# Where the second norm's moments, fc2 and the transposes of the second norm stand in a Swin block's unit loop

**Profiler page.** How to read it: one execution, slowest core, us unless ns; L and a number is a source line. 1 busy time by engine, 2 the same in 40 slices (tenths; PEclk the granted TensorE clock), 3 DMA queues, 4 the chain that set the end, 5 groups by cost and what they waited for, 6 DMA issues and landing times.

```text
span 4405.6 us, 200936 instructions
## 1 busy us (share of the span) xinstructions
PE 4148.5 (94%) x88985; PEld 3129.1 (71%) x88985; DVE 3755.1 (85%) x8676; ACT 3023.9 (69%) x4390; POOL 2704.0 (61%) x3362
## 2 busy tenths in 40 slices
PE   3999999999999999999999999999999999999999
PEld 0677777777777777777777777777777777777777
DVE  3788888888888888888888888888888888888886
ACT  0667767777777767767767766776776776766765
POOL 0665665665665666666666666666666666666665
PEclk9999999999999999999999999999999999999999
DMA  2001101101101101101101101011011011011011
GB/s 57 14 25 29 29 25 29 29 25 29 28 25 29 29 25 29 29 25 28 29 25 29 28 26 29 25 29 29 25 28 29 25 29 27 26 29 27 26 29 28
DMA packets 50679, 121.97 MB, mean 28 GB/s; under 512 B 19194, under 2 KB 20314, under 8 KB 49450
## 3 DMA queue, kind: packets, MB, share of 16 engines
q1 hardware_dynamic: 45586, 107.88, 9.1%
q10 hardware_dynamic: 4234, 1.22, 0.1%
HBM read 57.36 MB, written 51.69 MB: 25 GB/s over the span
## 4 chain that ended last, share of the span: by engine, by line
PE 78%; ACT 9%; DVE 7%; issue 5%; ACTq 1%; POOL 0%; DMA 0%; DVEq 0%; POOLq 0%
PE GB L916 19%; PE GB L908 11%; PE AT L874 9%; PE GB L819 9%; DVE probs L659 6%; PE GB L829 6%; PE GB L899 5%; PE PV L888 5%; PE AT L851 4%; ACT probs L537 4%; PE AT L870 4%; PE AT L862 3%; ACT L544 3%; PE GB L812 2%; ACT gT L544 2%
## 5 line engine op out<-in xcount | busy, mean ns | idle before, releaser
L439 POOL TENSOR_SCALAR xn<-X,moments,rstd 112x128 f32<-112x128 f32 x1813 | 1413.5, 794 | 27.7 <-POOL rstd L432 27.7
L537 ACT ACTIVATE probs<-probs 113x784 f32<-113x784 f32 x1024 | 877.8, 857 | 508.2 <-DVE probs L659 496.1
L659 DVE TENSOR_TENSOR probs<-AT,bias 113x784 f32<-113x784 f32 x1024 | 948.5, 967 | 319.2 <-PE AT L874 319.2
L668 DVE TENSOR_REDUCE mneg<-AT 113x16 bf16<-113x784 f32 x1028 | 945.3, 961 | 119.0 <-PE AT L862 90.7
L424 POOL TENSOR_TENSOR divided<-by_query,inv 128x112 f32<-128x112 f32 x1026 | 367.8, 380 | 956.4 <-DVE inv L695 944.8
L916 PE MATMUL GB<-w,gT 128*112 128x128 f32 x7280 | 859.7, 276 | 1.1 <-issue 0.6
L908 PE MATMUL GB<-h2T,w 128*128 128x448 f32 (+1 forms) x2080 | 785.5, 511 | 55.1 <-ACT gT L544 52.3
L916 PEld LDWEIGHTS GB<-w,gT 128*112 128x112 f32 x7280 | 808.7, 177 | 17.8 <-issue 1.6
L432 POOL TENSOR_TENSOR rstd<-vareps,minus_half 112x7 f32<-112x7 f32 x259 | 388.8, 1501 | 690.1 <-DVE vareps L652 676.3
L908 PEld LDWEIGHTS GB<-h2T,w 128*128 128x128 f32 x2080 | 363.4, 189 | 332.7 <-ACT gT L544 168.6
L544 ACT ACTIVATE gT<-GB,bias 128x448 f32<-128x448 f32 (+1 forms) x1040 | 574.7, 587 | 23.0 <-PE GB L908 3.3
(11 more groups left out here) (62 smaller groups left out, 5168.0 us busy)
## 6 DMA issues: line engine op xcount, KB each, us to landing
X<-in_x SPq DMA_DIRECT2D x262, 112.0 KB
out_dram<-X SPq DMA_DIRECT2D x256, 112.0 KB
X<-in_x SPq DMA_DIRECT2D x262, 84.0 KB
out_dram<-X SPq DMA_DIRECT2D x256, 84.0 KB
first_hot<-k_hot SPq DMA_DIRECT2D x2, 1200.5 KB
vb<-k_hot SPq DMA_DIRECT2D x2, 384.5 KB
w<-in_L_conv_fc_w ACTq DMA_DIRECT2D x2, 256.0 KB
bias_scratch<-vb SPq DMA_DIRECT2D x2, 150.1 KB, 2.8
```

The source lines that it names most:

```text
L439: last = pool.tensor_scalar(dst[:, t, :], src[:, t, :], moments[i][:, t, 0:1], rstd[i][:, t:t + 1], ALU.subtract, ALU.mult)
L537: nc.scalar.activation(tile, tile, ACT.Exp).then_inc(probs_ready, 1)
L659: dve.tensor_tensor(probs[g % 2][0:ROWS_USED, strips, cols].rearrange("p r (w c) -> p r w c", c=PAIR), AT[0:ROWS_USED, strips, cols].rearr ...
L668: dve.tensor_reduce(mneg[g % 2][:, 2 * p:2 * p + 2, 0:2 * GW], AT[0:ROWS_USED, 2 * p:2 * p + 2, 0:SLOT].rearrange("p r (a k) -> p r a k", ...
```

**Timings so far.**

| | before |
|---|---|
| median of 3 runs (lowest to highest) | 4409.82 us (4409.44 to 4412.24) |
| the profiled execution, its time / its span | 4407.51 us / 4405.6 us |
| TensorE matmul busy | 4148.5 us, 94% |
| VectorE busy | 3755.1 us, 85% |
| ScalarE busy | 3023.9 us, 69% |
| GpSimd busy | 2704.0 us, 61% |
| granted TensorE clock | 0.999 of full speed |
| chain that ended last | PE 78%, ACT 9%, DVE 7%, issue 5% |

**Task.**

```python
shortcut = x
h = _layernorm(x, norm1_g, norm1_b)
h = jnp.roll(h, shift=(-SS, -SS), axis=(1, 2))
hw = h.reshape(B, H // WS, WS, W // WS, WS, C).transpose(0, 1, 3, 2, 4, 5).reshape(-1, N, C)
qkv = hw @ qkv_w + qkv_b
...
attn = jnp.einsum('bhnd,bhmd->bhnm', q * SCALE, k)
attn = attn + bias[None]
attn = attn.reshape(B, NW, NH, N, N) + MASK[None, :, None]
attn = jax.nn.softmax(attn.reshape(-1, NH, N, N), axis=-1)
ow = jnp.einsum('bhnm,bhmd->bhnd', attn, v)
...
ow = ow @ proj_w + proj_b
...
x = shortcut + h
xt = x.reshape(B, H * W, C)
m = _layernorm(xt, norm2_g, norm2_b)
m = jax.nn.gelu(m @ fc1_w + fc1_b, approximate=False)
m = m @ fc2_w + fc2_b
xt = xt + m
return xt.reshape(B, H, W, C)
```

**Modification.** Four things are moved; no arithmetic is changed. On VectorE the second norm's moments (seven aggregations and one addition) leave step 1, where they stood right behind the statistics, and stand behind step 2's maxima. On TensorE fc2's first half (16 matmuls) is cut 8 and 8 around step 2's maximum pass, where all 16 stood ahead of it, and 2 of the 12 matmuls of fc2's second half go ahead of step 3's maximum pass, where all stood behind it. The second norm is signalled after four slots and after seven, and the transposes of each half wait for their own signal. On GpSimd the last two slots of the second norm come behind the division of step 3's heads.

```diff
@@ normalise (GpSimd)
-                if slots[-1] == WS - 1:
+                if slots[-1] == WS - 1 or i == 1 and slots[-1] == HALVES[0] - 1:
                     last.then_inc(normed[i], 1)
@@ add_fc2_bias
-                pool.wait_ge(normed[1], n)
+                pool.wait_ge(normed[1], 2 * n)
@@ GpSimd, the unit loop
                     add_proj_bias(nxt, n1)
+                    divide_heads(group + 2)
                     inverse_deviation(1, n2)
-                    divide_heads(group + 2)
-                    normalise(1, X2[past], xn2, n2, range(WS))
+                    normalise(1, X2[past], xn2, n2, range(HALVES[0]))
+                    normalise(1, X2[past], xn2, n2, range(HALVES[0], HALVES[0] + 1))
                     divide_heads(group + 3)
+                    normalise(1, X2[past], xn2, n2, range(HALVES[0] + 1, WS))
                     add_fc2_bias(past, n2)
@@ VectorE
-            def layernorm_stats(i, src, n):
+            def layernorm_stats(i, src):
 
                 for t in range(WS):
                     last = dve.bn_stats(stats[i][:, t, :], src[:, t, :])
                 last.then_inc(stats_done[i], 1)
+
+            def layernorm_moments(i, n):
+
                 wait_apart(dve, stats_done[i], n)
@@ VectorE, the unit loop
                         maxima((g + 2) % GROUPS, group + 2)
+                        if g == 2:
+                            layernorm_moments(1, u4 + (j + 1))
                         turn_back((g - 1) % GROUPS, group, oT[(j if g else j - 1) % 2])
...
                         if g == 1:
-                            layernorm_stats(1, X2[past], u4 + (j + 1))
+                            layernorm_stats(1, X2[past])
@@ TensorE
-            def turn_rows(s, key):
+            def turn_rows(s, key, normed_halves):
 
                 for half, x in enumerate("ab"):
+                    pe.wait_ge(normed[1], normed_halves + half)
...
-            def fc2(s, key, half):
-                wait_all_read(pe, s, [(*key, f"H{4 * half + c}") for c in range(4)])
-                bank, full = wait_bank(pe, s, (*key, "F" + "ab"[half]))
...
+            def fc2(s, key, half, first, end):
+
+                b, n = used(s, (*key, "F" + "ab"[half]))
+                if first == 0:
+                    wait_all_read(pe, s, [(*key, f"H{4 * half + c}") for c in range(4)])
+                    wait_bank(pe, s, (*key, "F" + "ab"[half]))
+                for i, c in [divmod(m, 4) for m in range(first, end)]:
+                    last = mm(GB[b][0:TOK, i * C:(i + 1) * C], gT[half][:, c, i * TOK:(i + 1) * TOK],
+                              w2[:, c, :], start=(c == 0), stop=(c == 3))
+                if end == 4 * HALVES[half]:
+                    last.then_inc(gb_full[b], 1)
@@ TensorE, the unit loop
                         if g == 2:
-                            fc2(s, (j,), 0)
+                            fc2(s, (j,), 0, 0, 8)
                             wait_all_read(pe, s, [(j, x) for x in ("Qa", "Qb", "Ka", "Kb")])
                         if g == 3:
                             pe.wait_ge(normed[0], s * UNITS + (j + 3))
                             turn_windows(s, (j, "T1"))
+                            fc2(s, (j,), 1, 0, 2)
                         wait_apart(pe, st_drained, 2 * group + 2)
                         scores_for_max(g2, j2 % 2, kind2)
...
                         if g == 2:
+                            fc2(s, (j,), 0, 8, 16)
                             values(s, j)
                         if g == 3:
-                            fc2(s, (j,), 1)
-                            pe.wait_ge(normed[1], s * UNITS + (j + 1))
-                            turn_rows(s, (j,))
+                            fc2(s, (j,), 1, 2, 12)
+                            turn_rows(s, (j,), s * (2 * UNITS) + 2 * j + 1)
```

More of the change, by code:

```diff
@@ L481, in _ @@
             inverse_deviation(1, TURNS * UNITS + 1)
-            normalise(1, X2[BUFS - 1], xn2, TURNS * UNITS + 1, range(WS))
+            normalise(1, X2[BUFS - 1], xn2, TURNS * UNITS + 1, range(HALVES[0]))
+            normalise(1, X2[BUFS - 1], xn2, TURNS * UNITS + 1, range(HALVES[0], WS))
             add_fc2_bias(BUFS - 1, TURNS * UNITS + 1)
@@ L725, in _ @@
             dve.wait_ge(x_in[0], MOVED)
-            layernorm_stats(0, X[0], 1)
+            layernorm_stats(0, X[0])
+            layernorm_moments(0, 1)
             dve.wait_ge(x_in[1], MOVED)
             dve.wait_ge(normed[0], 1)
-            layernorm_stats(0, X[1], 2)
+            layernorm_stats(0, X[1])
+            layernorm_moments(0, 2)
             dve.wait_ge(mneg_set, 1)
@@ L752, in _ @@
                             dve.wait_ge(x_in[nxt], s * (UNITS // BUFS * MOVED) + MOVED * (1 + (j + 2) // BUFS))
-                            layernorm_stats(0, X[nxt], u4 + (j + 3))
+                            layernorm_stats(0, X[nxt])
+                            layernorm_moments(0, u4 + (j + 3))
                         if g == 1:
-                            layernorm_stats(1, X2[past], u4 + (j + 1))
+                            layernorm_stats(1, X2[past])
                         if g == 2:
@@ L765, in _ @@
             residual(0, ("back", 1), 3, TURNS * UNITS - 1, STORED + MOVED * (2 * PAIRS - 1))
-            layernorm_stats(1, X2[3], TURNS * UNITS + 1)
+            layernorm_stats(1, X2[3])
+            layernorm_moments(1, TURNS * UNITS + 1)
             dve.wait_ge(x2_biased, TURNS * UNITS + 1)
@@ L983, in _ @@
             fc1(0, ("back", 0), range(4, 8))
[L984 to L987, removed]
+            fc2(0, ("back", 0), 0, 0, 16)
+            fc2(0, ("back", 0), 1, 0, 12)
+            turn_rows(0, ("back", 1), 2 * TURNS * UNITS + 1)
             wait_read(pe, 0, ("back", 1, "Ta"))
@@ L990, in _ @@
             fc1(0, ("back", 1), range(8))
-            fc2(0, ("back", 1), 0)
-            fc2(0, ("back", 1), 1)
+            fc2(0, ("back", 1), 0, 0, 16)
+            fc2(0, ("back", 1), 1, 0, 12)
 _INS = ["x"] + ["L0_conv_" + n for n in (
```

**Effect.** Run time went down by 1.0%.

The changed kernel takes 4364.42 us (median of 4 runs, 4363.78 to 4364.53) against 4409.63 us before (4407.0 to 4412.24): ratio 0.9897, 95% interval 0.988 to 0.9914, 45.2 us or 0.35 us in each of 128 units. The profiled execution took 4364.53 us, its span is 4362.7 us.

A forecast was written before the change was run, and what follows sets the result against it. The prediction took TensorE to bound the unit loop, with only its waits for VectorE to win: 0.68 - 0.2 = about 0.45 us a unit, times 128 = 57 us, so 4353 us. It predicted 4355 us, between 4330 and 4392.

The forecast's parts named there:

- all three terms of its sum: Per unit: 0.68 us of waits won, 0.1 us charged for the later second norm, 0.05 us for extra changes of work.
- 0.38 of 0.68 us a unit: Step 3: two early fc2 matmuls (0.48 us) cover TensorE's 0.38 us wait ahead of the maximum pass.
- The waits of 86.8 us for VectorE go, 0.68 us a unit: TensorE's waits in steps 2 and 3: 47.1 us ahead of the maximum pass, 39.7 us ahead of the next scores, both go.
- The moments leave the way, and step 2's maximum pass starts without a wait: Step 2: VectorE's bias additions can begin about 1.9 us earlier and end before half of fc2's first part does.
- 0.05 us a unit for the extra changes of work: TensorE in the unit loop: a charge of 0.05 us a unit for the extra changes of work.
- 0.1 us a unit for the second norm that comes late: Step 3: second norm ends near 2018.4, TensorE wants its last three slots near 2018.5; 0.1 us a unit charged.
- 0.68 - 0.2 = about 0.45 us a unit: Whole unit: waits won less the charges, given as about 0.45 us a unit, 57 us over 128 units, so 4353 us.

**Why the prediction came out as it did.**

Forecast was 4355 us (4330 to 4392), faster; the kernel took 4364.42 us against 4409.63 us before. Direction and range held; the account behind them held in part, and all three terms of its sum were too small. The forecast gave the larger part of the gain, 0.38 of 0.68 us a unit, to the move that proved the main cause, but too little.

**The main cause of the measured gain is the two matmuls of fc2's second half that now stand ahead of step 3's maximum pass.** Put alone into the kernel before, they took it from 4410.4 to 4358.5 us, 51.9 us, where the whole change won 45.2 us. Step 3 fell from 7.48 to 7.04 us: TensorE's wait for VectorE's bias additions was filled with work that had to be done anyway. With these two matmuls moved the rest of the change wins nothing more: the whole took 6 us longer than they did alone, a difference that is not clear of noise, since the intervals of the two ratios overlap. Without them the rest wins 16.8 us.

**"The waits of 86.8 us for VectorE go, 0.68 us a unit."** Right in that 1.9 us of them is left. But the term was mis-sized. It was read from the matmuls' rows; the gaps at the weight loads ahead of them shrank by 120.6 us, 0.94 us a unit. The larger figure fits the times. In one unit the way to step 3's scores became 0.33 us shorter, and step 3's maximum pass came only 0.02 us later though 0.62 us of fc2 went ahead of it; 0.33 and 0.60 us are 0.93 us.

**"The moments leave the way, and step 2's maximum pass starts without a wait."** Right in mechanism: with the moments alone put back into step 1 the changed kernel took 4471.6 us (one run), 107 us more, TensorE waiting 104.5 us ahead of the pass. With the seven aggregations alone put back and only the addition of eps left behind the maxima it took 4386.7 us, so 85 of those 107 us hang on that single addition. But what step 2 nets is little, 8.68 to 8.51 us a unit: the 0.33 us won ahead of step 3's scores (2.25 us from v's first load to the scores' before, 1.92 us after) lost 0.19 us to the cut.

**"0.05 us a unit for the extra changes of work."** The first term that failed: a cut of a run of f32 matmuls cost about 0.19 us here. Sixteen weight loads twice took 3.87 us, where thirty-two in one run took 3.68 us; four and twenty took 2.79 us against 2.60 us for twenty-four. That is 0.38 us a unit. By the profile's page fc2's matmuls were busy 913.8 us against 859.7 us before, 54.1 us more for equal work, 0.42 us a unit; neighbouring runs overlap in that figure, so I take it as an upper bound.

**"0.1 us a unit for the second norm that comes late."** The second term that failed, again by size: the wait cost 33.2 us, 0.26 us a unit. With all seven slots normalised ahead of step 3's division the changed kernel took 4331.2 us instead of 4364.4 us. The forecast had the norm's end right: near 2018.4 in the time of the unit that it was read from, and 2018.35 by the changed kernel's unit (1997.77, set off by 20.58 us so that both steps 2 begin together). What it had wrong is TensorE's arrival, near 2018.5 by forecast and 2018.15 measured: that it came earlier fits the larger gain ahead of it, and so it waited 0.2 us. What can be spared in GpSimd's chain is the division of 0.72 us that stands ahead of the last two slots. An edge that fits so closely is not a cost near zero; what more is won on TensorE ahead of it turns into wait.

**"0.68 - 0.2 = about 0.45 us a unit."** The sum doesn't follow from its own terms: the two charges are 0.15 us, not 0.2 us, and 0.68 less 0.15 is 0.53 us a unit, 68 us, so 4342 us. This slip of 11 us brought the forecast nearer to the measured time.

The books by the weight loads, per unit: 0.94 won, 0.38 for the two cuts, 0.26 for the late norm, leaves 0.30 us against 0.35 us measured (45.2 / 128). Without the late norm 0.56 us are left against 0.60 us measured (77.3 / 128, with the seven slots first); with the matmuls' 0.68 us in place of 0.94 us it would be 0.30 us. The forecast's 0.45 us was close by luck: its gross gain and its costs were both too small, by 0.26 us and by 0.49 us, and its sum was worked out too low.

That the parts interact is seen in four times. Without the two early matmuls the changed kernel took 4391.8 us, 16.8 us under the kernel before. Those two alone give 51.9 us. The sum is 68.7 us; the whole gives 45.2 us, and 77.3 us (4408.6 to 4331.2) with the wait at the second norm's transposes taken away. Step 2's parts hold only together: the moments behind the maxima with fc2's first half uncut took 4599.0 us (one run), since the moments then follow a maximum pass that is late, and TensorE waited 182.9 us for the second norm.

**What to carry to other kernels.**

Try each part of a compound reordering alone: here one move out of four, alone, was worth at least as much as the whole. When filler work is put into a wait on the busiest engine, follow the time to the next meeting on that path; the producer there needs at least as much slack as was won, or its order must change with it. Read the length of a wait on TensorE from the weight loads as well as from the matmuls, and charge each cut of a run of f32 matmuls, about 0.2 us here, against it. Read a duration over all units before reasoning from one: the addition that took 1.25 us in one unit took 0.65 us in the median unit.

**What the runs showed of the hardware.**

A tiny VectorE instruction stood still until a GpSimd instruction ended. In one unit of the kernel before, the addition of eps on 112x7 elements took 1.25 us from 2005.13 to 2006.38, while GpSimd's addition of 112x896 ran from 2004.25 to 2006.36. Of the 259 such additions 131 took 0.17 us; the 128 of the second norm in the unit loop took 0.28 to 1.40 us, with a median of 0.65 us, and every one of them ended 0.02 to 0.04 us after GpSimd's addition. In the kernel with the moments back it is the same in all 128; one took 0.64 us, ending at 2033.57, GpSimd's at 2033.54. Moved to where GpSimd has nothing under way, none of 259 took over 0.172 us, and their busy time fell from 112.4 to 44.3 us. The Trainium skill, in "SBUF — State Buffer", section "Who interferes with whom", says that a `tensor_scalar` can take the port pair that VectorE shares with GpSimd, and that whoever issues first holds it for its whole instruction. The traces agree, with the 128 ends 0.02 to 0.04 us apart. The same section says that a VectorE instruction with at most one SBUF input, outside the 2-port modes, does not contend; the bias additions, which read PSUM and one tensor of SBUF, took 1.84 us for two at 1983.79 with GpSimd's addition under way (1983.15 to 1985.27), and none of the 1024 took over 0.976 us. The traces agree there too.

Why a cut costs 0.19 us was not tried. The traces show that 16 loads of a run took 1.80 us by themselves and 1.93 us up to the maximum pass's first load, and that four took 0.49 us and 0.62 us. No run tells apart what in the change of work takes that time.
